# A maximum pass that runs seventeen rows ahead, with each block's exponential products ahead of its max row

## The chip, the cores and the metric

The kernel runs on one core of a Trainium2 chip. Five engines work side by side, each through its own list of instructions in the order written: PE (TensorE, matrix products into PSUM), DVE (VectorE), ACT (ScalarE), POOL (GpSimd) and SP (which here only issues DMAs). They wait for each other through semaphores. The metric is device time in microseconds (us): the median of the runs shown is 635.33.

## The reference, cut to what matters

```python
x = layernorm(x + attn(x))       # x: 2 x 1024 tokens x 128; 16 heads of 8, ALiBi bias
x = layernorm(x + ffn(x))        # ffn: a small attention over the batch of two, then a top-2 mixture of 8 experts

# attn, for each sequence and head
scores = q @ k.T / sqrt(8) - slope[h] * abs(i - j)
attn = softmax(scores, axis=-1)  # rows of 1024
out = attn @ v

# ffn, cut
probs = softmax(ln(hidden) @ router); top_p, top_i = top_k(probs, 2)
# tokens sorted by expert, capacity 640 each: gelu(x @ w1[e]) @ w2[e], weighted, added back
```

## The kernel before

The attention takes most of the time. It is cut into 32 units (`UNITS`): a unit m is two heads and half of a sequence's queries (512). A unit has two passes over the scores, eight blocks (`NB`) each.

The **max pass** gives every query row its maximum. A max row k = 8m + i is 128 queries against all 1024 keys: two products of 512 columns (`max_half`, line 786, products at L780) and a small one of 128 columns (L783) that adds the bias on the diagonal block. They fill a pair of PSUM banks; there are two pairs (`max_pair`, line 298), so max row k waits until DVE has reduced row k - 2 (`reduce_row`, line 1212, semaphore `mx_used`). When the eight rows of a unit are reduced, POOL splits the maxima into three bf16 parts (`split_max`, line 535), DVE transposes them (`swap_max`, line 1218), and SP stores them to DRAM and loads them back as three more rows of the unit's query operand (`load_max`, line 391).

The **exponential pass** computes the same scores again, transposed, with the maximum already taken off: for a block j two products (`exp_half`, line 806, one for each head; also at L780, told apart by their operands: `q_stacks,k_stacks` here, `k_stacks,q_stacks` in the max pass). Where the block lies on the diagonal, two small products at L783 stand with them; that is so for one of the two halves of a unit. Each product goes to a bank of a ring of three (`RING`, `ring_bank`, line 796), which ACT evicts with an exponential (`exponent`, line 1063, L1068; semaphores `ring_full` and `ring_read`). An entry n waits until entry n - 3 is evicted. ACT evicts the entries strictly in ring order.

After each half unit (four blocks) PE does the **value products** of four older blocks (`values`, line 813, 16 products of 256 columns at L822); this group is called V below.

In between stand the **late stages**: normalisation, projections, routing of the four chunks of tokens, chunk by chunk as their heads are finished. The table `AT` (line 82) says after how many halves a stage of a chunk comes, and `hooks(half)` lists the stages of a half. PE and ACT do them at the start of a half (`late`, lines 828 and 1077), DVE at its end (line 1258). Those on PE use the same ring: `T1` and `T2` (L842, L872) transpose a chunk, and ACT evicts the bank into `turned` with scale and bias (L1101, L1111); `RANK` (L885) waits for `hot_any`, the last thing that DVE's `ROUTE_B` makes (L1340). The halves of the table that matter here, counted from the end of the chunk's 16 halves: `T1` 10, `T2` 15, `ROUTE_A` 17, `ROUTE_B` 18, `RANK` 19; from `T2` on the stages of chunk 2, and all of chunk 3, stand in the tail behind the loop.

The main loop on PE (line 915) goes unit by unit. Before it, the 16 max rows of units 0 and 1 are computed; in it, row j of unit m is: the max row of unit m + 2, then the two exponential products of unit m. Ahead of row 0 PE waits for the unit's maxima (`max_loaded`) and for the operands of unit m + 2 (`loaded`). DVE's loop (line 1358) runs over the same rows: the reduction of row j of unit m + 2, at j = 2 the swap of unit m + 1, and at j = 3 and 7 the late stages of the half.

Of the kernel before, what the change touches and what calls it, by code (L numbers as in the profile page):

```python
# [18 lines left out]
NB = N // P  # L19
NT = S * NB  # L20
HALF = N // 2
QUARTER = N // 4
RING = 3
WIDE_RING = 7
TURN_COLS = 32
GROUP = 4
# [3 lines left out]
PARTS = 3  # L30
# [5 lines left out]
SLOTS = 4  # L36
# [12 lines left out]
UNITS = CHUNKS * UNITS_C  # L49
# [95 lines left out]
def loads_by(m):  # L145

    return sum(5 - 4 * (k == 0) + (k % UNITS_C < SLOTS) for k in range(m % SLOTS, m + 1, SLOTS))

def body(nc, t):  # L150

    with ExitStack() as ctx:
# [85 lines left out]
        ld_w, ld_bias, ld_const, ld_slopes = sem("ld_w"), sem("ld_bias"), sem("ld_const"), sem("ld_slopes")  # L238
# [475 lines left out]
        def _(pe):  # L714
# [71 lines left out]
            def max_half(m, i, h):  # L786

                k, slot, e = NB * m + i, m % SLOTS, i // 4
                if h == 0 and k >= 2:
                    pe.wait_ge(mx_used, k - 1)  # L790
                mm = scores(max_pair(k)[:, h, :], q_stacks[0:K_MAX, slot, P * i:P * (i + 1)],
                            k_stacks[0:K_MAX, slot, e, HALF * h:HALF * (h + 1)], m, e, i, (m // UNITS_C) % 2 == h)
                if h == 1:
                    mm.then_inc(mx_full, 1)
# [101 lines left out]
            pe.wait_ge(x_kept[3], 1)  # L896
            pe.wait_ge(first_loaded, 16 * 3 * PARTS)
            pe.wait_ge(loaded[0], 16 * TABLES)
            for m in range(2):
                if m == 1:  # L900
                    pe.wait_ge(loaded[1], 16 * loads_by(1))
                for i in range(NB):
                    if m == 0 and i == 1:
                        pe.wait_ge(qf_ready, 4)
                        pe.wait_ge(v_kept, 3)
                    if m == 0 and i == GROUP:
                        pe.wait_ge(loaded_direct, 16 * 3 * PARTS)
                    for h in range(2):
                        max_half(m, i, h)
                    first_work(NB * m + i)  # L910
            pe.wait_ge(ld_slopes, 16)
            pe.wait_ge(late_kept, 5)
            pe.wait_ge(qf_ready, 8)

            for m in range(UNITS):
                for group in range(2):
                    for stage, c in hooks(2 * m + group):
                        late(stage, c)
                    for j in range(GROUP * group, GROUP * (group + 1)):
                        if j == 0:  # L920
                            pe.wait_ge(max_loaded[m % SLOTS], 16 * turn_of(m))
                            if m + 2 < UNITS:
                                pe.wait_ge(loaded[(m + 2) % SLOTS], 16 * loads_by(m + 2))
                        if m + 2 < UNITS:
                            for h in range(2):
                                max_half(m + 2, j, h)
                        for e in range(2):
                            exp_half(m, j, e)
                    if group == 1:
                        values(m, 0)  # L930
                    elif m > 0:
                        values(m - 1, 1)
# [232 lines left out]
        def _(dve):  # L1165
# [92 lines left out]
            def late(stage, c):  # L1258
# [86 lines left out]
                if stage == SLOT:  # L1345
# [9 lines left out]
                                      ALU.add).then_inc(slots_ready, 1)  # L1355
                    dve.wait_ge(slots_ready, c + 1)

            for m in range(-2, UNITS):
                for i in range(NB):
                    if m + 2 < UNITS:  # L1360
                        reduce_row(m + 2, i)
                    if i == 2 and 0 <= m + 1 < UNITS:
                        swap_max(m + 1)
                    if i % GROUP == GROUP - 1 and m >= 0:
                        for stage, c in hooks(2 * m + i // GROUP):
                            late(stage, c)
# [147 lines left out]
```

## Time and profile before

| | |
|---|---|
| runs | 634.46, 635.33, 636.42 us; median 635.33 |
| profiled execution | 632.58 us, span from first to last instruction 630.7 |
| busy in the span | PE 524.3 (83%), DVE 397.6 (63%), ACT 344.0 (55%), POOL 215.4 (34%) |
| main loop | 46 to 455 us; TensorE clock granted in full from 49 on |
| tail and experts | 455 to 631 us |

PE's matrix products overlap by a part of their length, so a busy PE is no sign that it never waits; starts of products are the better thing to read. A steady unit takes 12.17 us in two halves, 6.16 for the one with the diagonal blocks and 6.01 for the other.

### The profile page before, as it was taken

The numbers are of one execution on the slowest core, as the hardware profiler recorded it, in microseconds if no ns is written. First come the engines' busy times: TensorE is split into PE (matmuls) and PEld (weight loads), VectorE is DVE, ScalarE is ACT, GpSimd is POOL, SyncE is SP. The second block draws the span as 40 slices with busy tenths as digits, with TensorE's granted clock in tenths as the row PEclk, the third lists the DMA queues.
The fourth block names the chain that finished last, engine by engine and source line by source line (L and its number), as shares of the span: only waits on it lengthen the run. The fifth ranks groups of instructions, "written<-read, shape, count | busy, mean of one in ns | idle before, by whom it ended". The sixth has DMA issues, their size and how long they took to land.

```text
span 630.7 us, 11471 instructions
## 1 busy us (share of the span) xinstructions
PE 524.3 (83%) x4355; PEld 286.0 (45%) x4355; DVE 397.6 (63%) x654; ACT 344.0 (55%) x669; POOL 215.4 (34%) x394
## 2 busy tenths in 40 slices
PE   6579999999999999999999999998913306999930
PEld 4234444444444545444454444444512305888720
DVE  2598777777988677898758799876074321232227
ACT  4147666676768667667767665776802101323304
POOL 4635643111034161036314004710415150445440
PEclk9699999999999999999999999999955556999985
DMA  6632352223223222212212122200101002434124
GB/s 154 165 86 83 69 140 82 78 95 101 93 68 100 75 95 88 85 49 68 66 41 63 40 79 72 66 23 2 41 11 34 0 17 65 130 98 128 50 92 127
DMA packets 46999, 47.61 MB, mean 75 GB/s; under 512 B 12941, under 2 KB 36671, under 8 KB 46946
## 3 DMA queue, kind: packets, MB, share of 16 engines
q1 hardware_dynamic: 38610, 31.68, 17.7%
q0 software_dynamic: 5488, 12.73, 6.8%
q10 hardware_dynamic: 2848, 2.49, 1.3%
q8 instruction: 33, 0.54, 0.4%
q14 instruction: 20, 0.16, 0.1%
HBM read 31.42 MB, written 16.06 MB: 75 GB/s over the span
## 4 chain that ended last, share of the span: by engine, by line
PE 70%; DVE 16%; DMA 6%; issue 2%; ACT 2%; POOL 2%; SPq 0%; ACTq 0%; POOLq 0%; DVEq 0%
PE ps L780 31%; PE ps L822 16%; DVE row_max L1215 7%; PE ps L953 6%; PE ps L965 5%; PE ps L783 4%; PE ps L848 2%; DMA k_stacks<-k_dram 1%; DMA max_dram<-max_turned 1%; DVE heads L1267 1%; DMA k_dram<-parts 1%; DVE x_tok L1420 1%; PE ps L866 1%; PE ps L836 1%; PE ps L942 1%
## 5 line engine op out<-in xcount | busy, mean ns | idle before, releaser
L1215 DVE TENSOR_REDUCE row_max<-ps 128x1 f32<-128x1024 f32 x256 | 296.8, 1212 | 86.9 <-PE ps L780 44.3
L1068 ACT ACTIVATE probs<-ps 128x512 f32<-128x512 f32 x512 | 268.0, 608 | 86.0 <-PE ps L783 46.6
L780 PE MATMUL ps<-k_stacks,q_stacks 96*128 96x512 bf16 x512 | 164.0, 388 | 13.9 <-DVE row_max L1215 6.1
L780 PE MATMUL ps<-q_stacks,k_stacks 99*128 99x512 bf16 x512 | 160.8, 381 | 1.6 <-ACT probs L1068 1.6
L822 PE MATMUL ps<-probs,v_unit 128*32 128x256 f32 x2048 | 123.6, 382 | 0.0
L783 PE MATMUL ps<-distance,slope_eye 128*128 128x128 bf16 x512 | 113.4, 221 | 0.0
L780 PEld LDWEIGHTS ps<-k_stacks,q_stacks 96*128 96x128 bf16 x512 | 43.8, 99 | 94.9 <-DVE row_max L1215 36.0
L822 PEld LDWEIGHTS ps<-probs,v_unit 128*32 128x32 f32 x2048 | 60.1, 109 | 53.6 <-ACT probs L1068 10.3
L780 PEld LDWEIGHTS ps<-q_stacks,k_stacks 99*128 99x128 bf16 x512 | 48.8, 98 | 50.3 <-ACT probs L1068 12.7
L783 PEld LDWEIGHTS ps<-distance,slope_eye 128*128 128x128 bf16 x512 | 50.5, 99 | 25.6 <-issue 2.1
L1136 ACT ACTIVATE probs<-ps 128x640 f32<-128x640 f32 x32 | 22.5, 704 | 67.8 <-PE ps L953 67.8
L705 POOL DMA_INDIRECT yt<-prod_mix,y_to x40 | 38.9, 972 | 50.3 <-DVE prod_mix L1389 40.3
L532 POOL COPY v_unit<-v_all 128x128 f32<-128x128 f32 x32 | 9.2, 295 | 135.8 <-PE ps L822 135.8
L541 POOL TENSOR_TENSOR max_parts<-row_max,no_bits 128x8 bf16<-128x8 f32 x32 | 6.6, 205 | 118.2 <-DVE row_max L1215 118.1
L669 POOL DMA_INDIRECT xd<-row_of,slot_u x32 | 32.0, 1000 | 20.6 <-issue 11.4
L953 PE MATMUL ps<-probs,w 128*128 128x320 f32 x128 | 38.0, 452 | 1.2 <-DVE probs L1377 1.2
L965 PE MATMUL ps<-w,probs 128*128 128x128 f32 x280 | 32.4, 275 | 0.0
L965 PEld LDWEIGHTS ps<-w,probs 128*128 128x128 f32 x280 | 31.8, 192 | 0.0
L1376 DVE COPY columns<-probs 128x10 f32<-128x10 f32 x8 | 1.3, 166 | 44.8 <-PE ps L942 44.8
L953 PEld LDWEIGHTS ps<-probs,w 128*128 128x128 f32 x128 | 23.9, 199 | 12.3 <-ACT probs L1136 3.3
L942 PE MATMUL ps<-ident,probs 128*128 128x128 f32 x40 | 6.3, 292 | 16.7 <-DMA probs<-xd 16.7
L1387 DVE CAST y_to<-columns 128x5 uint32<-128x5 f32 x7 | 1.2, 172 | 23.8 <-PE ps L965 23.8
(183 smaller groups left out, 411.4 us busy)
## 6 DMA issues: line engine op xcount, KB each, us to landing
k_stacks<-k_dram SPq DMA_DIRECT2D x62, 144.0 KB
q_stacks<-q_dram SPq DMA_DIRECT2D x62, 72.0 KB
k_stacks<-in_c_alibi_k SPq DMA_DIRECT2D x32, 96.0 KB
w<-in_w SPq DMA_DIRECT2D x12, 256.0 KB, 2.9
xd<-blank POOLq DMA_DIRECT2D x8, 325.0 KB, 2.7
probs<-xd SPq DMA_DIRECT2D x8, 325.0 KB, 3.7
out_dram<-out_t SPq DMA_DIRECT2D x16, 128.0 KB
yt<-zeros POOLq DMA_DIRECT2D x4, 512.0 KB, 3.0
```

Of the source, the lines that this page charges most:

```text
L669: pool.indirect_dma_start(out=xd, out_offset=bass.IndirectOffsetOnAxis(ap=slot_u[c][:, k, j:j + 1], axis=0), in_=row_of[k][:, TC * c + j, ...
L705: pool.indirect_dma_start(out=yt, out_offset=bass.IndirectOffsetOnAxis(ap=y_to[u][:, a:a + 1], axis=0), in_=y_out[u][:, a, :], in_offset=N ...
L780: mm = pe.matmul(out, lhs, rhs, start=True, stop=not on_diagonal)
L783: mm = pe.matmul(out[:, a:a + P], slope_eye[:, head_of(m, e), :], distance[:], start=False, stop=True)
L822: mm = pe.matmul(ps_o[32 * c:32 * c + 32, :], v_unit[:, m % SLOTS, j, c // 2, :], probs[:, (NB * m + j) % KEPT, QUARTER * c:QUARTER * (c + ...
L848: mm = pe.matmul(out[:, (j % 2) * QKV:(j % 2 + 1) * QKV], turned[:, b, j * P:(j + 1) * P], wq_t[:], start=True, stop=True)
L942: mm = pe.transpose(ps[:, a // 4, (a % 4) * P:(a % 4 + 1) * P], x_in[u][:, a, 0:D], ident[:])
L953: mm = pe.matmul(ps[:, 2 + 2 * (f % 2) + h, 0:CAP // 2], w1[u][:, f * P:(f + 1) * P], x_in_t[u][:, h * CAP // 2:(h + 1) * CAP // 2], start ...
L965: mm = pe.matmul(ps[:, 6 + a // 4, (a % 4) * P:(a % 4 + 1) * P], act_t[u][:, f, a * P:(a + 1) * P], w2[u][:, f, :], start=(f == 0 and a % ...
L1068: act.activation(probs[:, k % KEPT, HALF * e:HALF * (e + 1)], ps[:, ring_of(n), :], ACT.Exp).then_inc(ring_read, 1)
L1136: act.activation(act_t[u][:, f, :].rearrange("p (h n) -> p h n", h=2), ps[:, 2 + 2 * (f % 2):4 + 2 * (f % 2), 0:CAP // 2], ACT.Gelu).then_ ...
L1215: dve.tensor_reduce(row_max[:, m % 2, i:i + 1], max_pair(k).rearrange("p a n -> p (a n)"), AX.X, ALU.max).then_inc(mx_used, 1)
```

## The change

A constant `LEAD` = 2 x 8 + 1 = 17 is new. Before the loop PE computes 17 max rows, not 16. In the loop a row is now: the two exponential products of row k = 8m + j, then the max row k + 17. In between a half's last exponential row and V there is thus a max row now, and behind V (and the late stages) the first exponential row comes next. The wait for a unit's operands moves into the new `max_row`, in front of the unit's first max row; the wait for the maxima stays in front of the first exponential row. DVE reduces one row ahead of its loop, and row k + 17 in it, so that every swap and every late stage on DVE stands one reduction later. ACT, POOL and SP keep their order.

```diff
+LEAD = 2 * NB + 1
...
-            for m in range(2):
-                if m == 1:
-                    pe.wait_ge(loaded[1], 16 * loads_by(1))
-                for i in range(NB):
...
-                    for h in range(2):
-                        max_half(m, i, h)
-                    first_work(NB * m + i)
-            pe.wait_ge(ld_slopes, 16)
+            def max_row(k):
+
+                m, i = k // NB, k % NB
+                if m > 0 and i == 0:
+                    pe.wait_ge(loaded[m % SLOTS], 16 * loads_by(m))
+                for h in range(2):
+                    max_half(m, i, h)
+
+            for k in range(LEAD):
...
+                if k == 2 * NB:
+                    pe.wait_ge(ld_slopes, 16)
...
+                max_row(k)
+                first_work(k)
...
                         if j == 0:
                             pe.wait_ge(max_loaded[m % SLOTS], 16 * turn_of(m))
-                            if m + 2 < UNITS:
-                                pe.wait_ge(loaded[(m + 2) % SLOTS], 16 * loads_by(m + 2))
-                        if m + 2 < UNITS:
-                            for h in range(2):
-                                max_half(m + 2, j, h)
                         for e in range(2):
                             exp_half(m, j, e)
+                        if NB * m + j + LEAD < NB * UNITS:
+                            max_row(NB * m + j + LEAD)
...
+            for k in range(LEAD - 2 * NB):
+                reduce_row(k // NB, k % NB)
             for m in range(-2, UNITS):
                 for i in range(NB):
-                    if m + 2 < UNITS:
-                        reduce_row(m + 2, i)
+                    k = NB * m + i + LEAD
+                    if k < NB * UNITS:
+                        reduce_row(k // NB, k % NB)
```

PE at the first `T1` (L842, at 206 us), before: exponential products of the last row, V, the transposes, then a max row (`k_stacks,q_stacks`) and an exponential row (`q_stacks,k_stacks`).

```order
L780 MATMUL ps<-q_stacks,k_stacks 128x512
L783 MATMUL ps<-distance,slope_eye 128x128
L822 MATMUL ps<-probs,v_unit 32x256 x16
L842 MATMUL ps<-ident,l 128x128 x4
L780 MATMUL ps<-k_stacks,q_stacks 128x512 x2
L783 MATMUL ps<-distance,slope_eye 128x128
L780 MATMUL ps<-q_stacks,k_stacks 128x512 x2
```

The same place of the changed kernel (its lines stand one further).

```order
L781 MATMUL ps<-q_stacks,k_stacks 128x512
L784 MATMUL ps<-distance,slope_eye 128x128
L781 MATMUL ps<-k_stacks,q_stacks 128x512 x2
L784 MATMUL ps<-distance,slope_eye 128x128
L823 MATMUL ps<-probs,v_unit 32x256 x16
L843 MATMUL ps<-ident,l 128x128 x4
L781 MATMUL ps<-q_stacks,k_stacks 128x512 x2
```

A max row has moved from behind the transposes to ahead of V, and the exponential row follows the transposes at once.

PE at the first `RANK` (L885 and L889, at 267 us), before, with `hot_any` from DVE as its operand.

```order
L822 MATMUL ps<-probs,v_unit 32x256 x16
L885 MATMUL ps<-hot_any,before 128x32
L889 MATMUL ps<-hot_any,ones 128x24
L889 MATMUL ps<-hot_any,ones 128x16
L889 MATMUL ps<-hot_any,ones 128x8
L780 MATMUL ps<-k_stacks,q_stacks 128x512
```

The same place of the changed kernel, from the max row ahead of V on.

```order
L781 MATMUL ps<-k_stacks,q_stacks 128x512
L784 MATMUL ps<-distance,slope_eye 128x128
L781 MATMUL ps<-k_stacks,q_stacks 128x512
L823 MATMUL ps<-probs,v_unit 32x256 x16
L886 MATMUL ps<-hot_any,before 128x32
L890 MATMUL ps<-hot_any,ones 128x24
L890 MATMUL ps<-hot_any,ones 128x16
L890 MATMUL ps<-hot_any,ones 128x8
L781 MATMUL ps<-q_stacks,k_stacks 128x512 x2
```

Here too the max row stands ahead of V; `hot_any` comes from a DVE whose reductions are those of the next fence.

DVE where the max pass begins, before: the bias of the values, then reductions (`row_max`) and the first two swaps (`max_turned`).

```order
L1197 TENSOR_TENSOR v_all<-ps,bias_all 128x16x8 x16
L1215 TENSOR_REDUCE row_max<-ps 128x1 x11
L1223 STREAM_TRANSPOSE max_turned<-max_parts 128x32
L1215 TENSOR_REDUCE row_max<-ps 128x1 x8
L1223 STREAM_TRANSPOSE max_turned<-max_parts 128x32
```

The same in the changed kernel.

```order
L1200 TENSOR_TENSOR v_all<-ps,bias_all 128x16x8 x16
L1218 TENSOR_REDUCE row_max<-ps 128x1 x12
L1226 STREAM_TRANSPOSE max_turned<-max_parts 128x32
L1218 TENSOR_REDUCE row_max<-ps 128x1 x8
L1226 STREAM_TRANSPOSE max_turned<-max_parts 128x32
```

Twelve reductions stand ahead of the first swap where eleven stood; from there on the two lists run alike, so each swap and each late stage has one reduction more ahead of it.

## Rows read from the trace of the kernel before

**Rows 1.** The page's chain that ended last, shares of the span by engine.

```profile
PE 70%; DVE 16%; DMA 6%; issue 2%; ACT 2%; POOL 2%; SPq 0%; ACTq 0%; POOLq 0%; DVEq 0%
```

**Rows 2.** Timeline of PE, a steady unit: start, length, what, count (k_stacks,q_stacks: max row).

```profile
150.04 0.60 PE L780 MATMUL ps<-k_stacks,q_stacks 96*128 96x512 bf16 x2
...
156.22 0.61 PE L780 MATMUL ps<-k_stacks,q_stacks 96*128 96x512 bf16 x2
...
156.72 0.60 PE L780 MATMUL ps<-q_stacks,k_stacks 99*128 99x512 bf16 x2
157.15 0.59 PE L780 MATMUL ps<-k_stacks,q_stacks 96*128 96x512 bf16 x2
...
158.20 0.61 PE L780 MATMUL ps<-k_stacks,q_stacks 96*128 96x512 bf16 x2
...
159.33 0.61 PE L780 MATMUL ps<-k_stacks,q_stacks 96*128 96x512 bf16 x2
...
160.36 1.93 PE L822 MATMUL ps<-probs,v_unit 128*32 128x256 f32 x32
162.22 0.60 PE L780 MATMUL ps<-k_stacks,q_stacks 96*128 96x512 bf16 x2
```

**Rows 3.** Timeline of DVE, the same unit; in brackets its idle time before.

```profile
156.92 3.49 DVE L1215 TENSOR_REDUCE row_max<-ps 128x1 f32<-128x1024 f32 x3 [1.55 <-PE ps L783]
```

**Rows 4.** The page's groups: busy us, mean ns of one, idle before.

```profile
L1215 DVE TENSOR_REDUCE row_max<-ps 128x1 f32<-128x1024 f32 x256 | 296.8, 1212 | 86.9 <-PE ps L780 44.3
L1068 ACT ACTIVATE probs<-ps 128x512 f32<-128x512 f32 x512 | 268.0, 608 | 86.0 <-PE ps L783 46.6
```

**Rows 5.** Timeline of PE, the last half, which has no max rows.

```profile
447.00 1.93 PE L822 MATMUL ps<-probs,v_unit 128*32 128x256 f32 x32
448.86 0.39 PE L780 MATMUL ps<-q_stacks,k_stacks 99*128 99x512 bf16 x1
```

**Rows 6.** Timeline of PE at the first turned copy.

```profile
206.03 0.66 PE L842 MATMUL ps<-ident,l 128*128 128x128 f32 x4
206.53 0.60 PE L780 MATMUL ps<-k_stacks,q_stacks 96*128 96x512 bf16 x2
```

**Rows 7.** Timeline of ACT at the same place.

```profile
206.73 0.78 ACT L1101 ACTIVATE turned<-ps,ln_columns 128x512 f32<-128x512 f32 x1 [1.59 <-PE ps L842]
207.44 4.20 ACT L1068 ACTIVATE probs<-ps 128x512 f32<-128x512 f32 x8
```

**Rows 8.** Timeline of PE, an exponential row stretched by the ring.

```profile
78.35 0.73 PE L780 MATMUL ps<-q_stacks,k_stacks 99*128 99x512 bf16 x2
```

**Rows 9.** Timeline of ACT at the same place.

```profile
78.00 3.08 ACT L1068 ACTIVATE probs<-ps 128x512 f32<-128x512 f32 x6
```

**Rows 10.** Timelines of PE at the first units and at both RANKs.

```profile
46.08 0.63 PE L780 MATMUL ps<-q_stacks,k_stacks 99*128 99x512 bf16 x1
...
54.63 0.39 PE L780 MATMUL ps<-k_stacks,q_stacks 96*128 96x512 bf16 x1
...
92.18 1.93 PE L822 MATMUL ps<-probs,v_unit 128*32 128x256 f32 x32
95.37 0.39 PE L780 MATMUL ps<-k_stacks,q_stacks 96*128 96x512 bf16 x1 [1.25 <-DMA q_stacks<-max_dram]
...
265.04 1.93 PE L822 MATMUL ps<-probs,v_unit 128*32 128x256 f32 x32
267.46 0.19 PE L885 MATMUL ps<-hot_any,before 128*128 128x32 bf16 x1 [0.49 <-DVE hot_any L1340]
...
373.77 0.19 PE L885 MATMUL ps<-hot_any,before 128*128 128x32 bf16 x1 [0.72 <-DVE hot_any L1340]
```

**Rows 11.** Timeline of DVE ahead of the first RANK.

```profile
267.21 0.20 DVE L1340 TENSOR_TENSOR hot_any<-hots 128x32 bf16<-128x32 f32 x1
```

**Rows 12.** Timeline of SP: loads of the maxima of units 0 and 4.

```profile
42.70 0.74 SPq L397 DMA_DIRECT2D q_stacks<-max_dram  x1
...
93.07 0.72 SPq L397 DMA_DIRECT2D q_stacks<-max_dram  x1
```

More of the change, by code:

```diff
@@ L898, in _ @@
             pe.wait_ge(loaded[0], 16 * TABLES)
-            for m in range(2):
-                if m == 1:
-                    pe.wait_ge(loaded[1], 16 * loads_by(1))
-                for i in range(NB):
[L903 to L907, printed above, removed]
-                    for h in range(2):
-                        max_half(m, i, h)
-                    first_work(NB * m + i)
-            pe.wait_ge(ld_slopes, 16)
+            def max_row(k):
[5 more added lines that the diff above has]
+            for k in range(LEAD):
+                if k == 1:
+                    pe.wait_ge(qf_ready, 4)
+                    pe.wait_ge(v_kept, 3)
+                if k == 2 * NB:
+                    pe.wait_ge(ld_slopes, 16)
+                if k == GROUP:
+                    pe.wait_ge(loaded_direct, 16 * 3 * PARTS)
+                max_row(k)
+                first_work(k)
             pe.wait_ge(late_kept, 5)
```

## The prediction

> **What bounds the kernel now.** I read the chain that ended last first: 70% of the span lies on PE [rows 1], so a microsecond counts only where PE waits or does more. Next came the PE timeline of a steady unit, in halves of four rows. PE never rests there for long: a half is four max rows (0.50 us each from first product to the exponential product: 156.22 to 156.72), four exponential rows (two products, 0.43) and then the value products V (1.86 from 160.36 to 162.22) [rows 2]. Four rows without waiting would take 4 x (0.50 + 0.43) = 3.72; from 156.22 to V at 160.36 pass 4.14. The difference is visible: rows 1 and 2 are 0.93 apart, row 3 starts at 158.20, 0.12 late, row 4 at 159.33, 0.20 late, and the rest (0.10) stands between the last product and V. Both late rows wait for DVE: the first reduction of that half starts at 156.92 and row 3, which reuses its PSUM pair, starts 1.28 later; reductions follow each other every 1.14, (3.49 - 1.212) / 2 [rows 3, 4]. This half has no diagonal block in its exponential products. Where there is one, two small products make a row 1.05 long and the two waits vanish; the half takes 6.16 (150.04 to 156.22), the other 6.00 [rows 2]. So there are 32 halves with waits of 0.32 each, 10 us in all, and 32 without.
>
> **The change, part by part.**
>
> *The steady halves: 0.* On PE the chain of max row, exponential row, max row, exponential row is the same as before; what moves is V (and the late stage behind it), which now stands behind one more max row. Before, a half is V, M1 E1 M2 E2 M3 E3 M4 E4; now V, E1 M2 E2 M3 E3 M4 E4 M5. I start the clock at V's end in a half without diagonal. M2 ends at 0.43 + 0.50 = 0.93; DVE starts 0.20 later (156.92 against 156.72, where M1 ends), at 1.13. M4, which needs that pair back, may start at 1.13 + 1.28 = 2.41; PE is there at 2.30, so it waits 0.11. M5 needs the next one: 2.41 + 1.14 = 3.55, PE is there at 2.41 + 0.93 = 3.34: 0.21. The sum is 0.32, as before; two waits have moved by one row. DVE has a row more to do while V runs, and a row less after it. The price rests on V behind a max row costing what it costs behind an exponential row. The trace has no such pair; the nearest rows are V followed by an exponential row, 1.86 from 447.00 to 448.86, the same as V before a max row [rows 2, 5]. I take 0; a hundredth either way in each of 60 halves gives -0.6 to +0.6.
>
> The Trainium skill has a rule on such gaps: Perfetto Trace Analysis, section Optimization Strategy, says that the same gap repeating on the engine that should be saturated can mean that there isn't enough SBUF or PSUM for the next tile. The change leaves two PSUM pairs for max rows, so by that rule the gap stays (0); by what running further ahead suggests it would go (-10, the first rival). The trace agrees with the page so far as the gap ends when a pair comes free; no run here has a third pair.
>
> *The two turned copies: +1.4.* ACT evicts the bank of a late stage in the order of the program, ahead of the next row's exponentials. The eviction with scale and bias is the long one: PE's transposes start at 206.03, the next product at 206.53; ACT starts at 206.73, 0.20 after their end, and its next exponential at 207.44, 0.71 later [rows 6, 7]. Before, the max row M1 (0.49) stands between the transposes and E1, so the first exponential product was done at 206.53 + 0.49 + 0.22 = 207.24 and ready at 207.44 at the earliest: nothing was lost. Now E1 follows at once, ready 0.42 after the transposes' end, and ACT is free at 0.91. Three ring banks are all that the exponentials have: E2's second product waits for the bank of E1's first, free about 0.69 after its eviction starts (78.35 + 0.73 - 0.38 = 78.70 for the product, 78.00 for the eviction [rows 8, 9]). That is 0.91 + 0.69 = 1.60, where PE would be at 0.43 + 0.50 + 0.22 = 1.15, or with a diagonal at 0.55 + 0.50 + 0.27 = 1.32: 0.45 or 0.28 late. In a half without a diagonal 0.2 of it falls into the wait for DVE; I take 0.25 there and 0.3 (rounded) with one. The code has five such places in the loop (T1 of three chunks, T2 of two, three without a diagonal): 3 x 0.25 + 2 x 0.3 = 1.35. Bounds: 0 if DVE's waits hide all, 5 x 0.45 = 2.3 if none. The plain copies (projections, scores) last less, and I leave them at 0.1 in all.
>
> *The routing product: +1.0.* RANK on PE stands behind V and waits for hot_any, the end of DVE's second routing part. V ends at 265.04 + 1.86 = 266.90, hot_any at 267.41, RANK starts at 267.46 [rows 10, 11]; the second place waits 0.72 [rows 10]. Now DVE does one reduction more (1.14) before that part, and PE one max row more (0.50) before V. The wait grows by 1.14 - 0.50 = 0.64. The first routing part stands one reduction later too, and shortens the waits of the half before by about 0.1; I take 0.5, twice. Bounds: 0.3 and 0.64 each. The other DVE stages (reciprocals, SLOT, norms) push the next reductions as before, only M4 and M5 in place of M3 and M4: 0, with -0.1 to +0.4.
>
> *The first units: +0.1.* Three things, of which the last swallows the others. The swap of the maxima of unit 0 stands one reduction later on DVE, so the load at 42.70 moves to 43.84; from the issue of such a load to the product that waited for it 2.30 passed at unit 4 (93.07 to 95.37), which gives 46.14, where the first exponential product stands at 46.08: +0.1 [rows 10, 12]. The first V has M5 ahead of it while DVE is behind: M4 waited until 54.63, so M5 may go 1.14 later, at 55.77, and PE is there at 55.57: +0.2 [rows 10]. But at 95.37 PE waited 1.25 for the maxima of unit 4 [rows 10], loaded at 93.07 [rows 12]. That wait ends at a landing, whatever came before. The max row behind it now runs before V, which gives back up to 0.5. Against this, that row's own load (unit 6) is now wanted some 3 us sooner, just ahead of the V at 92.18, and the loads behind unit 3's exponentials start 0.4 later with them. The exponential row that started at 95.87 starts between 95.4 and 96.3. I take +0.1, bounds -0.5 and +0.5. Elsewhere the loads of a unit are wanted one V (1.86) earlier; nothing but the first units waits for one now.
>
> *The end: -0.1.* The last max rows are reduced a little sooner and the score stage behind them with it. The tail and the experts are untouched.
>
> Sum: 0 + 1.35 + 0.1 + 1.0 + 0.1 - 0.1 = +2.4 us (rounded). The profiled execution took 632.58 (span 630.7), the median of the runs shown is 635.33; I put the difference on the median: **637.7**, 0.4% slower. A measurement of this kernel can tell about 0.3%, 1.9 us, from no change.
>
> **The rivals.**
>
> *Faster: the row behind V gives DVE a head start that lasts.* Then the two waits of 0.32 in the 32 halves go: -10 + 2.4, 627.5. For it: DVE rests about 1.3 in every half, and PE works meanwhile. Against: it rests just as long after the change, since the spacing of the max rows grows by the same V; a reduction every 1.14 against a row of 0.93 falls behind again by row 4. It decides if row 4 of a half without diagonal starts without a wait. 5%.
>
> *No change: the late terms are hidden.* If the landing at unit 4 gives the full 0.5 back, DVE's waits cover the turned copies (0.2 each instead of 0.27) and RANK waits 0.3 more rather than 0.5, then -0.5 + 1.0 + 0.6 = about +1.1; with the steady halves a hundredth better +0.5: 635.8. For it: the loop has 10 us of waiting in which a delay can vanish. Against: half of the places stand in halves with a diagonal, which have no such wait. 34%.
>
> *Slower still: the exponentials' ring becomes a bound in steady halves.* Now E4 comes 0.2 sooner after E1 than before, and its second product needs E3's first eviction: E1's first is ready at 0.42, the fifth starts at 0.42 + 4 x 0.49 = 2.4 (spacing (3.08 - 0.608) / 5 [rows 4, 9]), its bank is free at 3.07, and PE is there at 3.12. That is 0.05 to spare, and 0.2 more hides behind M5's wait. In the 15 halves in which ACT also copies an output (0.25) nothing is left; 0.1 to 0.25 there gives +1.5 to +4: 639 to 642. 11%.
>
> **How the numbers follow.** Forecast 50%, no change 34%, worse 11%, head start 5%. The range goes from 634.6 (the landing and the small bounds below no change) to 640.3 (turned copies unhidden, some ring waits); about 1 in 10 lies on either side. Slower by over 0.3% is the worse case and most of the forecast, 0.57; faster by over 0.3% the head start and a little, 0.07; the rest, 0.36, stays within.
>
> **What would show it.** Right: in halves without diagonal the late rows are the third and fourth max row after V, with the same 0.32, and the period stays 6.00 and 6.16; RANK waits 1.0 to 1.3; after each turned copy the second exponential row stretches by 0.3 or more; PE no longer shows 1.25 at 95. Wrong: a period other than these by more than 0.03, a PE wait for a load of a unit, or a DVE rest that is shorter than before.

## The result, and the profile after

The changed kernel takes 637.42 us in the median of 8 runs (636.85 to 639.32); the kernel before, run beside it, 635.05 (634.46 to 636.42). The ratio is 1.0042, with a 95% interval of 1.0026 to 1.0058: 0.4% slower. Its profiled execution took 639.28 (span 637.2).

The chain that ended last still lies on PE, as in [rows 1].

```profile
PE 69%; DVE 16%; DMA 4%; ACT 4%; issue 3%; POOL 1%; ACTq 1%; another core or an unknown queue 1%; SPq 0%; POOLq 0%; DVEq 0%
```

PE's longest waits in the main loop (us in total, times, longest). In the same view of the kernel before, the routing product waited 1.2 in two places, and a wait of 1.3 for `q_stacks<-max_dram` stood in the list.

```profile
PE ps L781 <- DVE row_max L1218: 3.2, 5, 1.2
PE ps L886 <- DVE hot_any L1343: 2.3, 2, 1.2
PE ps L781 <- ACT probs L1071: 1.5, 1, 1.5
```

A steady first half of a unit without diagonal, timeline of PE (start, length, what), to set beside [rows 2], and DVE's reductions in it, beside [rows 3].

```profile
144.89 0.61 PE L781 MATMUL ps<-q_stacks,k_stacks 99*128 99x512 bf16 x2
145.33 0.60 PE L781 MATMUL ps<-k_stacks,q_stacks 96*128 96x512 bf16 x2
...
146.26 0.59 PE L781 MATMUL ps<-k_stacks,q_stacks 96*128 96x512 bf16 x2
...
147.31 0.60 PE L781 MATMUL ps<-k_stacks,q_stacks 96*128 96x512 bf16 x2
...
147.81 0.59 PE L781 MATMUL ps<-q_stacks,k_stacks 99*128 99x512 bf16 x2
148.44 0.60 PE L781 MATMUL ps<-k_stacks,q_stacks 96*128 96x512 bf16 x2
...
149.03 1.93 PE L823 MATMUL ps<-probs,v_unit 128*32 128x256 f32 x32
150.90 0.39 PE L781 MATMUL ps<-q_stacks,k_stacks 99*128 99x512 bf16 x1
```

```profile
146.02 3.49 DVE L1218 TENSOR_REDUCE row_max<-ps 128x1 f32<-128x1024 f32 x3 [1.46 <-PE ps L784]
```

The four max rows stand 0.93, 1.05 and 1.13 apart: the third is 0.12 late, the fourth 0.20, and V, now ahead of an exponential row, takes 1.87 where it took 1.86. The half lasts 6.01.

The second half of a unit looks the same up to its last max row, which is the first row of a new unit.

```profile
114.35 0.60 PE L781 MATMUL ps<-q_stacks,k_stacks 99*128 99x512 bf16 x2
...
116.77 0.39 PE L781 MATMUL ps<-k_stacks,q_stacks 96*128 96x512 bf16 x1
...
117.27 0.60 PE L781 MATMUL ps<-q_stacks,k_stacks 99*128 99x512 bf16 x2
117.99 0.59 PE L781 MATMUL ps<-k_stacks,q_stacks 96*128 96x512 bf16 x2
...
118.56 1.93 PE L823 MATMUL ps<-probs,v_unit 128*32 128x256 f32 x32
120.43 0.39 PE L781 MATMUL ps<-q_stacks,k_stacks 99*128 99x512 bf16 x1
```

From the exponential row to that max row pass 0.72, not 0.63 (147.81 to 148.44 above): it is 0.28 late, and the half, from 114.35 to 120.43, lasts 6.08 or 6.09. Where the row waits, one sees it at the weight loads (PEld). The first line is this row, the second the row at 148.44; in brackets the idle time before and what ended it.

```profile
117.95 0.13 PEld L781 LDWEIGHTS ps<-k_stacks,q_stacks 96*128 96x128 bf16 x2 [0.47 <-issue]
```

```profile
148.43 0.11 PEld L781 LDWEIGHTS ps<-k_stacks,q_stacks 96*128 96x128 bf16 x2 [0.41 <-DVE row_max L1218]
```

The kernel before has this instruction as often (28 times between 57 and 440), but on a product that stands behind V and is free to go: from V to it pass 1.87 (154.35 to 156.22), as to a row without it.

The first turned copy, PE and ACT, answers [rows 6, 7].

```profile
207.05 0.66 PE L843 MATMUL ps<-ident,l 128*128 128x128 f32 x4
207.55 0.60 PE L781 MATMUL ps<-q_stacks,k_stacks 99*128 99x512 bf16 x2
...
208.58 0.88 PE L781 MATMUL ps<-q_stacks,k_stacks 99*128 99x512 bf16 x2
```

```profile
207.75 0.78 ACT L1104 ACTIVATE turned<-ps,ln_columns 128x512 f32<-128x512 f32 x1 [2.10 <-PE ps L843]
208.43 2.54 ACT L1071 ACTIVATE probs<-ps 128x512 f32<-128x512 f32 x5
```

The second exponential row behind the transposes takes 0.88 where others take 0.60, and it already starts 0.11 late: the first one starts at 207.55, a steady row is 0.92 or 0.93 long, and this one stands 1.03 later. With a ring of three it needs the bank of the copy, and the copy ends at 208.53. The two routing products answer [rows 10].

```profile
266.42 1.93 PE L823 MATMUL ps<-probs,v_unit 128*32 128x256 f32 x32
269.51 0.19 PE L886 MATMUL ps<-hot_any,before 128*128 128x32 bf16 x1 [1.16 <-DVE hot_any L1343]
...
377.26 0.19 PE L886 MATMUL ps<-hot_any,before 128*128 128x32 bf16 x1 [1.16 <-DVE hot_any L1343]
```

And the unit at which PE waited 1.25 in [rows 10] goes through without a wait, V's start and the exponential product behind it:

```profile
94.07 1.93 PE L823 MATMUL ps<-probs,v_unit 128*32 128x256 f32 x32
95.94 0.39 PE L781 MATMUL ps<-q_stacks,k_stacks 99*128 99x512 bf16 x1
```

The two profiled executions are 6.7 us apart, the medians 2.4. The loop (up to the last half's first product, 448.86 and 452.12) accounts for 3.26. The rest lies in the tail, whose code is the same. In the windows below (of before, then of after) the columns are busy us and instructions of PE, PEld, DVE, ACT and POOL, then the granted clock of TensorE, share and GB/s of the DMA.

```profile
525.00:530.00 5.00, 3.82 (x10) 2.25 (x9) 1.01 (x2) 0.70 (x1) 0.00 (x0) 0.50 0.27 67
530.00:535.00 5.00, 5.00 (x30) 4.02 (x29) 1.01 (x2) 2.11 (x3) 0.00 (x0) 0.96 0.01 3
```

```profile
530.00:535.00 5.00, 5.00 (x10) 3.23 (x11) 0.00 (x0) 1.24 (x2) 0.00 (x0) 0.50 0.25 67
535.00:540.00 5.00, 5.00 (x33) 4.18 (x33) 1.01 (x2) 1.59 (x3) 0.00 (x0) 0.92 0.00 0
```

The experts' first product starts at 526.62 and at 529.80, and the TensorE clock is granted in full (2.4 GHz, up from 1.2) from about 530 in the one, from about 536 in the other. From the last half's first product to the end it takes 181.9 in the profile of before, and 183.3 to 186.4 in the thirteen others of this case: the profile of before is the shortest of all there. So I compare loops by their own starts, and totals by medians.

### The profile page after: what moved, and what is told of

The parts are those of the page before. It is cut to its first block, busy times and chain, and to the rows that moved or that the text cites. A ratio compares the mean times of both kernels' runs of the same rounds, so it can differ in the third digit from the quotient of the medians.

```text
span 637.2 us, 11499 instructions
## 1 busy us (share of the span) xinstructions
PE 527.7 (83%) x4355; PEld 288.2 (45%) x4355; DVE 398.4 (63%) x654; ACT 339.1 (53%) x669; POOL 215.3 (34%) x394
## 4 chain that ended last, share of the span: by engine, by line
PE 69%; DVE 16%; DMA 4%; ACT 4%; issue 3%; POOL 1%; ACTq 1%; another core or an unknown queue 1%; SPq 0%; POOLq 0%; DVEq 0%
PE ps L781 30%; PE ps L823 16%; DVE row_max L1218 7%; PE ps L956 6%; PE ps L968 5%; PE ps L784 4%; ACT probs L1071 2%; DMA k_stacks<-k_dram 1%; PE ps L849 1%; DVE heads L1270 1%; DVE x_tok L1426 1%; PE ps L867 1%; PE ps L837 1%; PE ps L945 1%; POOL xd L670 1%
## 5 line engine op out<-in xcount | busy, mean ns | idle before, releaser
L1071 ACT ACTIVATE probs<-ps 128x512 f32<-128x512 f32 x512 | 264.1, 620 | 82.2 <-PE ps L784 45.5
L781 PE MATMUL ps<-q_stacks,k_stacks 99*128 99x512 bf16 x512 | 164.7, 384 | 2.6 <-ACT probs L1071 1.5
L781 PEld LDWEIGHTS ps<-k_stacks,q_stacks 96*128 96x128 bf16 x512 | 45.6, 99 | 75.7 <-DVE row_max L1218 20.8
```

The source lines that it names most:

```text
L781: mm = pe.matmul(out, lhs, rhs, start=True, stop=not on_diagonal)
L1071: act.activation(probs[:, k % KEPT, HALF * e:HALF * (e + 1)], ps[:, ring_of(n), :], ACT.Exp).then_inc(ring_read, 1)
```

## The experiments

A half is counted here from its first exponential product to the next half's. This table, worked out from those starts, holds the halves on which the verdicts rest; the last line leaves out halves 0 to 8, of which 0, 1 and 7 differ from run to run. T halves below are the five behind a T1 or T2 (26, 31, 42, 47, 58), RANK halves the two that end with a RANK (34 and 50).

| half | before | after | e1 | e2 | e3 | e4 |
|---|---|---|---|---|---|---|
| 11 (second half, no diagonal) | 6.01 | 6.09 | 6.08 | 6.09 | 6.01 | 6.01 |
| 19 (second half, diagonal) | 6.15 | 6.20 | 6.20 | 6.20 | 6.15 | 6.15 |
| 26 (T1) | 8.69 | 8.87 | 8.87 | 8.69 | 8.87 | 8.69 |
| 31 (T2) | 7.06 | 7.27 | 7.27 | 7.12 | 7.27 | 7.07 |
| 34 (its end: RANK) | 7.30 | 7.79 | 6.57 | 7.80 | 7.88 | 6.65 |
| 35 (behind it) | 6.01 | 6.07 | 6.42 | 6.07 | 6.00 | 6.34 |
| 7 (before unit 4) | 7.34 | 6.09 | 6.09 | 6.09 | 9.24 | 7.49 |
| half 9 to half 63 | 346.8 | 350.0 | 348.1 | 348.9 | 348.9 | 345.7 |

**e1: the routing term.** DVE's late stages of a half ahead of its last reduction.

```diff
+                    if i % GROUP == GROUP - 1 and m >= 0:
+                        for stage, c in hooks(2 * m + i // GROUP):
+                            late(stage, c)
                     k = NB * m + i + LEAD
                     if k < NB * UNITS:
                         reduce_row(k // NB, k % NB)
...
-                    if i % GROUP == GROUP - 1 and m >= 0:
-                        for stage, c in hooks(2 * m + i // GROUP):
-                            late(stage, c)
```

> The changed kernel, but on DVE the late stages of a half stand ahead of the half's last reduction, as many reductions behind the maxima as in the kernel before. Theory (the routing term is the order on DVE: one reduction of 1.14 us more ahead of hot_any): the waits of RANK for hot_any fall from 1.1 to 1.2 us to 0.1 or less, as PE now has a max row (0.5) more ahead of them than in the kernel before, where they were 0.49 and 0.72; the two halves with RANK get 1.0 shorter together, the loop ends 1.0 to 2.0 us sooner than in the changed kernel (the other late stages on DVE delay a max row that now comes after V, as before), the median falls to about 636. Rival (the wait comes from PE's side or from V's new place): RANK still waits 1.1 or more and the loop ends where it did.

Median 636.72; ratio to the kernel before 1.0029 (1.0011 to 1.0047). RANK follows V at once:

```profile
265.79 1.93 PE L823 MATMUL ps<-probs,v_unit 128*32 128x256 f32 x32
267.66 0.19 PE L886 MATMUL ps<-hot_any,before 128*128 128x32 bf16 x1
```

The two halves shrink by 2.46 in all (1.0 was expected), the two behind them give 0.48 back, and the loop is 2.0 shorter than after's. The theory holds; the edit even takes away what RANK waited in the kernel before.

**e2: the turned copies.** T1 and T2 ahead of V on PE.

```diff
-                        late(stage, c)
+                        if stage not in (T1, T2):
+                            late(stage, c)
...
+                    for stage, c in hooks(2 * m + group + 1):
+                        if stage in (T1, T2):
+                            late(stage, c)
                     if group == 1:
                         values(m, 0)
```

> The changed kernel, but on PE the transposes T1 and T2 stand ahead of the value products V of the half before (ACT's order is the same), so that 1.9 us of V lie between the transposes and the exponential products that wait for ACT. Theory (ACT's copy of the transposes, 0.71 us long, stretches the next exponential row by way of the ring): the five halves with T1 or T2 get back to the periods of before, 0.2 shorter each, 1.0 in all, the loop ends 1.0 us sooner, median about 636.4. Rival (the copy is not the cause, the transposes merely cost more where they stand): those five halves stay 0.2 longer than before.

Median 637.17; 1.0029 (1.0014 to 1.0045). PE, then ACT, at the first copy:

```profile
205.02 0.60 PE L843 MATMUL ps<-ident,l 128*128 128x128 f32 x4
205.55 1.93 PE L823 MATMUL ps<-probs,v_unit 128*32 128x256 f32 x32
...
208.35 0.59 PE L781 MATMUL ps<-q_stacks,k_stacks 99*128 99x512 bf16 x2
```

```profile
205.66 0.78 ACT L1108 ACTIVATE turned<-ps,ln_columns 128x512 f32<-128x512 f32 x1
```

The copy now lies beside V, the second exponential row takes 0.59, and the five T halves take 8.69, 7.12, 8.85, 6.99 and 7.84 (before: 8.69, 7.06, 8.84, 6.91, 7.83). The second and fourth keep 0.06 and 0.08: they are second halves, with the price that e3 looks at. The loop is 1.1 shorter, 0.9 of it in the T halves and 0.25 in the five halves ahead of them, in which the transposes now stand ahead of V. The medians can't carry this by themselves: 637.17 and 637.42 differ by less than their intervals.

**e3: the two waits.** The wait for a unit's operands one exponential row earlier.

```diff
-                if m > 0 and i == 0:
+                if m > 0 and i == 0 and k < LEAD:
                     pe.wait_ge(loaded[m % SLOTS], 16 * loads_by(m))
...
+                        if j == NB - 1 and m + 3 < UNITS:
+                            pe.wait_ge(loaded[(m + 3) % SLOTS], 16 * loads_by(m + 3))
                         for e in range(2):
                             exp_half(m, j, e)
```

> The changed kernel, but within the loop the wait for a unit's operands stands ahead of the exponential row in front of the unit's first max row, not on that max row itself. The loads have landed at least 1 us before in either place. In the changed kernel each second half is 0.07 longer than before (6.08 for 6.01 without diagonal, 6.20 for 6.16 with), and in them it is the last max row, the first of a unit, that starts late by 0.29 where the prediction's recurrence has 0.21. Theory (two waits on one product, of which one is still open, cost 0.07): those halves go back to 6.01 and 6.16, the loop ends 1.1 us sooner than in the changed kernel, median about 636.3. Rival (the odd half is longer for what DVE, POOL or the ring do in it): they stay at 6.08 and 6.20.

The steady second halves are back at 6.01 and 6.15, and DVE releases the weights directly, as in the first halves:

```profile
119.82 0.11 PEld L781 LDWEIGHTS ps<-k_stacks,q_stacks 96*128 96x128 bf16 x2 [0.42 <-DVE row_max L1220]
```

From half 9 on the loop is 1.1 shorter, as the theory has it. But the median is 638.80, 1.0046 (1.0024 to 1.0068), no better than after. My text said that the operands had landed at least 1 us before. For unit 6 they had not: PE waited 1.63 for them, and half 7 took 9.24.

```profile
PE ps L781 <- DMA k_stacks<-k_dram: 1.6, 1, 1.6
```

**e7: the two waits, the other way round.** A second wait, complete from the start, on every max row that had only one.

```diff
                     pe.wait_ge(loaded[m % SLOTS], 16 * loads_by(m))
+                elif k >= LEAD:
+                    pe.wait_ge(ld_slopes, 16)
```

> The changed kernel, with one more wait on every max row of the loop that had only the one for DVE; its semaphore (a constant's load) is complete long before. Theory (on a product with two waits the one for DVE stands as an instruction of its own, and the weights are loaded only behind it, 0.07 later): the first halves of units without diagonal go from 6.01 to 6.08 as well, the last row ahead of V then starting 0.28 late; second halves stay at 6.08 and 6.20, first halves with diagonal stay or gain up to 0.05; 1 to 2 us more than the changed kernel from half 9 to half 63 (350.0). Rival (the cost belongs to the wait for loads, or to the first row of a unit): 350.0, first halves 6.01.

The first halves without diagonal go from 6.01 to 6.08 (half 16), those with diagonal from 6.16 to 6.21 (half 10); the second halves don't move. Within half 16 the rows that don't wait for DVE stand where they stood (0.44 and 1.37 behind the half's first product in both kernels), second wait or not. The weight load of a row that waits shows "issue" now in first halves too:

```profile
147.56 0.13 PEld L781 LDWEIGHTS ps<-k_stacks,q_stacks 96*128 96x128 bf16 x2 [0.48 <-issue]
```

From half 9 on the loop takes 351.0, 0.9 more than after's: just under the 1 to 2 expected, since the RANK waits shrink from 2.3 to 1.9 as PE comes later. The rival falls: the price belongs to a second wait on a product that waits, not to loads or to a unit's first row. The median of four runs, 641.86 (1.0104, interval 1.0057 to 1.0151), is higher than the loop explains.

**e5 and e6: the two halves of the change.** e5 leaves LEAD at 16 and turns the order; e6 takes LEAD = 17 and leaves the order.

```diff
-LEAD = 2 * NB + 1
+LEAD = 2 * NB
```

```diff
-                        for e in range(2):
-                            exp_half(m, j, e)
                         if NB * m + j + LEAD < NB * UNITS:
                             max_row(NB * m + j + LEAD)
+                        for e in range(2):
+                            exp_half(m, j, e)
```

> One half of the change: the exponential products stand ahead of their max row, but the max pass runs sixteen rows ahead, as in the kernel before. A unit's first max row is then the first one behind V, which never waits for DVE. Theory (turned copies and routing follow from the order in a row, the 0.07 of each second half from a unit's first row being the last ahead of V): the halves with T1 or T2 are 0.2 longer than before, RANK waits 1.1 to 1.2 at both places, but the second halves keep 6.01 and 6.16; from the first product of half 9 to that of half 63 it takes 2.0 us more than the kernel before (346.8), where the changed kernel takes 3.2 more; median 637.0. Rival (the 0.07 comes with the new order itself): 3.2 more, 6.08 and 6.20.

> The other half of the change: the max pass runs seventeen rows ahead, but a max row stands ahead of its exponential products, as before. A unit's first max row is then the fourth behind V, which waits 0.20 for DVE in halves without diagonal. Theory: no turned copy and no routing term (waits of RANK 0.5 and 0.7), but 0.07 in the second halves without diagonal (6.08) and 0 to 0.05 in those with; 0.6 to 1.2 us more than before from half 9 to half 63, and the wait of 1.25 for the maxima of unit 4 is back; median 636.0. Rival (the 0.07 comes with the order): second halves as before, 0 more, median 635.4.

e5: the T halves are 0.97 longer than before in all, the RANK halves 1.16, and the second halves keep 6.01 and 6.15, all as expected. The loop from half 9 takes 351.0, not 348.8: 1.9 more come in halves 59 and 60, which I hadn't seen. With 16 rows and this order the last max row of all stands last in half 59 (0.52 longer). DVE's score stage comes behind its reduction, ACT's exponential of the scores behind that, and ACT evicts nothing meanwhile (it rests 4.37 for DVE, before 3.35): the eighth exponential product of half 60 waits 2.09 for it (before: 1.56). The V behind it ran at a granted clock of 0.50 (from 438 to 440; before it was 1.00) and took 3.29 instead of 1.93.

```profile
437.52 0.61 PE L781 MATMUL ps<-q_stacks,k_stacks 99*128 99x512 bf16 x1 [2.09 <-ACT probs L1072]
438.06 3.29 PE L823 MATMUL ps<-probs,v_unit 128*32 128x256 f32 x32
```

e5's median is 639.03, 1.0043 (1.0015 to 1.0071). e6: RANK waits 1.2 in all, as in the kernel before, the T halves are unchanged (0.1 in all), the second halves without diagonal take 6.08. So T and RANK come from the order, and the 0.07 from the seventeenth row, each alone. From half 9 the loop takes 348.5, 0.5 more than my upper end; halves 38 and 54 are 0.4 and 1.1 longer, in no other order of the rows, which stays unexplained, and halves 59 and 60 are 1.1 shorter, since the wait for ACT there falls to 0.62.

e6's median, 641.91, 1.0085 (1.0054 to 1.0115), lay far above what its loop explains, so I ran it once more.

> The kernel of the seventeen rows with a max row ahead of its exponential products, once more. In the first look at it the first transposes waited 8.4 us for the first load of the weights, where every other trace shows 5.1; the loop from half 9 to half 63 took only 1.7 us more than before, yet the median lay 5.4 above. If the first load was an accident of that run, the first exponential product stands at 45 to 47 us again and the median is 1 to 2 us above that of the kernel before; if the kernel itself brings it, 4 to 6 above, with the first exponential product at 49 or later. The second halves without diagonal take 6.08 either way.

Median 640.46, 1.0066 (1.0040 to 1.0091); the loop from half 9 takes 348.5 again. The wait of 8.4 for the first load did not come back (5.1 this time; my text is wrong in that every other trace shows 5.1, before has 6.2), but the first exponential product stands at 48.8, and half 7 takes 9.48. Against before the loop starts 2.7 us later here, 3.9 in the first run. One max row more than in either kernel stands ahead of it, 0.9 at the clock of that stretch. Most of the rest are waits for loads: for `k_stacks<-k_dram` 2.5 here and 1.1 in the first run (before 0.2), and for the first load 2.2 more in the first run. Why these land so late stays open.

**e4 and e8: all three edits.** e4 is e1, e2 and e3 together; e8 leaves unit 6's wait on the max row.

```diff
-                if m > 0 and i == 0 and k < LEAD:
+                if m > 0 and i == 0 and (k < LEAD or m == 6):
...
-                        if j == NB - 1 and m + 3 < UNITS:
+                        if j == NB - 1 and m + 3 < UNITS and m + 3 != 6:
```

> The edits of the three others together: DVE's late stages ahead of a half's last reduction, T1 and T2 ahead of V, the wait for a unit's operands on the exponential row in front. If the three terms (routing 1.05, turned copies 1.04, load wait 1.1) are independent, the loop ends 3.2 us sooner than in the changed kernel and with the kernel before, or up to 1 us ahead of it, since RANK waited 1.2 there: median 634 to 635. If they hide behind each other (a shorter half only lengthens the next wait), the loop ends less than 2 us sooner: median 635.5 or more.

> The kernel with all three edits (DVE's late stages ahead of a half's last reduction, T1 and T2 ahead of V, the wait for a unit's operands on the exponential row ahead), but for unit 6, whose operands land only just in time and for which PE waited 1.51 at 92 us, the wait stays on the max row. Theory: that half takes 6.09 to 6.6 where it took 7.49, the end of it then being set by the landing of the maxima of unit 4; all other halves as with the three edits; loop 0.5 to 1.4 sooner than there, median 634.0 to 634.5, 0.15 to 0.2% ahead of the kernel before. Rival (the loads of unit 6 or the maxima of unit 4 set that place whatever stands there): no gain over the three edits, median 635.0.

e4: median 635.01, 0.9993 (0.9972 to 1.0013), level with the kernel before. From half 9 the loop takes 345.7, 4.3 less than after's; the three edits alone gave 2.0, 1.1 and 1.1, together 4.2. The terms are independent. From half 9 on e4 is 1.1 ahead of before; half 7, where after had gained 1.25, takes 7.49 again (before 7.34). From its own first product to the last half it is thus 1.0 us shorter than before, 0.16%; the interval of the medians holds both this and no change. e8 shows that the place of that wait is not the cause: half 7 takes 7.64, and the max row waits as long. Its theory falls. Median 635.34, 0.9979 (0.9957 to 1.0001).

```profile
94.46 0.39 PE L781 MATMUL ps<-k_stacks,q_stacks 96*128 96x512 bf16 x1 [1.54 <-DMA k_stacks<-k_dram]
```

**e11 and e12: what unit 6 waits for.** From 82 to 91 POOL also issues four loads of expert weights, 256 KB each (`w<-in_w`). Two more kernels issue them at units 17 and 18 instead: e11 is e4 with that, e12 the kernel before.

```diff
-                if m in (2, 3):
-                    u = m - 2
+                if m in (17, 18):
+                    u = m - 17
```

> The kernel with all three edits (DVE's late stages ahead of a half's last reduction, T1 and T2 ahead of V, the wait for a unit's operands on the exponential row ahead), with the four loads of the first experts' weights (256 KB each, issued on POOL from 83 to 90 us) moved to units 17 and 18. Theory (the waits of 1.25 to 1.6 for the operands of unit 6 or the maxima of unit 4 are the share that these loads take of the DMA engines: unit 6's operands landed 9 to 10 us after the issue of their last load, those of unit 7 after 6.5): half 7 takes 6.0 to 6.2 where it took 7.49, with no wait for a DMA in the loop; median 1.3 us below that kernel, 633.7 on the scale on which the kernel before is 635.4, 0.3 to 0.4% ahead of it. Rival (the landing is set by something else, or the loads cost as much at unit 17): half 7 stays over 7, or another half takes the wait; median as with the three edits, 0.0 to 0.1% ahead.

> The kernel before, with the four loads of the first experts' weights moved to units 17 and 18 in the same way. Theory: its wait of 1.25 for the maxima of unit 4 goes, half 7 takes 6.0 to 6.1 where it took 7.34, nothing else changes; median 1.2 us below the kernel before, 0.2%. Rival: the wait stays, no gain.

SP's queue shows the difference: first e4, then e11. The load of the maxima is issued when their store has landed, 6.0 behind the store in e4, 2.5 in e11.

```profile
87.86 0.35 SPq L396 DMA_DIRECT2D max_dram<-max_turned  x1
93.88 0.72 SPq L398 DMA_DIRECT2D q_stacks<-max_dram  x1
```

```profile
87.58 0.35 SPq L396 DMA_DIRECT2D max_dram<-max_turned  x1
90.11 0.72 SPq L398 DMA_DIRECT2D q_stacks<-max_dram  x1
```

Half 7 takes 6.01 in both, and no wait for a DMA is left among PE's waits in the loop. e11: median 632.87, 0.9959 of the kernel before (0.9942 to 0.9975). e12: 634.35, 0.9971 (0.9949 to 0.9994). So e11 is faster than both kernels; the kernel before would gain more than half of that too: half 7 gives 1.33 in both, and from half 9 on e11 is another 1.1 ahead; by the ratios it is 0.29 of 0.41%.

**e9: the routing edit on the kernel before.** The diff of e1, with the reductions of before.

> The kernel before, with DVE's late stages ahead of a half's last reduction. The routing product waited 0.49 and 0.72 for DVE there already. Theory: both waits go, the halves behind them give 0.1 to 0.4 back, as with the same edit in the changed kernel; the loop ends 0.5 to 1.0 us sooner than before, median 634.5. Rival (reductions that stand behind the stages hold up max rows by as much): no gain, median 635.3.

Median 636.30, 0.9991 (0.9969 to 1.0014): no gain. The RANK halves shrink by 1.3 and give back 0.3, but at half 59 the score stage stands ahead of the last reduction, and the wider ring of the last halves opens late, as it needs the last reduction, on PE and on DVE:

```profile
432.99 1.93 PE L780 MATMUL ps<-q_stacks,k_stacks 99*128 99x512 bf16 x8 [2.43 <-DVE row_max L1215]
```

```profile
428.45 1.42 DVE L1289 TENSOR_TENSOR prod_mix<-qkv 128x256 f32<-128x256 f32 x4
...
431.63 1.22 DVE L1215 TENSOR_REDUCE row_max<-ps 128x1 f32<-128x1024 f32 x1
```

That costs 1.7, so both the theory (0.5 to 1.0 sooner) and its rival missed the place. With the changed kernel's seventeen rows the last reduction lies ahead of that stage, and e1 has no such wait (half 59: 5.67, before 5.65).

## Why the prediction was right, and where it was not

The forecast was 637.7, measured are 637.42. Term by term, from the starts of halves in the two traces:

| term | forecast | measured |
|---|---|---|
| all other halves, steady or with another late stage | +0.1 (steady 0, -0.6 to +0.6; plain copies 0.1) | +1.2 |
| turned copies, five halves | +1.35 | +1.05 |
| routing, two halves | +1.0 | +1.04 |
| first units, up to half 8 | +0.1 | +0.06 |
| end | -0.1 | -0.08 |
| sum | +2.4 | +3.3 |

*The steady halves* are where it failed. The working was right for first halves, to the hundredth: third and fourth row late by 0.12 and 0.20, 6.01. It took V behind a max row as the only doubt, and treated every max row as alike. But in a second half the last row, which waits for DVE, is the first of a unit, and the wait for the operands moves with it. The prediction named that wait only for the landing ("nothing but the first units waits for one now"), which is true, and missed that a wait that is long fulfilled isn't free on a product that waits for something else: 0.07 to 0.09 in each steady second half without diagonal, 0.03 to 0.06 with one, +1.3 over all second halves from half 9 on (T and RANK halves left out) against -0.1 in first halves. Its own test caught it: "a period other than these by more than 0.03". e3 takes it away, e7 adds it where it wasn't. The seventeenth row alone brings it (e6), the order alone does not (e5). Another of its signs of being wrong, a shorter rest of DVE, came too and meant nothing: DVE rests 0.09 to 0.12 less in halves without diagonal (1.46 above, 1.55 in [rows 3]), but 0.12 to 0.20 more in those with one.

*The turned copies* came by the path described: the copy 0.7 long, then a late second exponential row, and no wait that hides it all. The prediction counted only that row's second product, 0.45 late; at the first T1 its first product is 0.11 late and the row stretches by 0.28 more, 0.39 in all, of which DVE's waits hide 0.2 as forecast. Forecast were 0.25 and 0.3 a place, the halves grew by 0.18 to 0.26. In the two T2 halves 0.06 and 0.08 of that is the second wait; e2 takes away 0.15 to 0.20 a place, 0.9 in all.

*The routing* came as described: waits of 1.16 at both places, where 1.0 to 1.3 stood, and +0.49 and +0.56 for 0.5 each. e1 removes it.

*The first units* met their number by luck. The argument was that half 8 starts when the maxima of unit 4 have landed, whatever came before. They had landed at 94.99, and PE came at 95.94, too late to wait for them. Half 7 started 1.31 later than before, where 0.3 was forecast up to there, and gave 1.25 back. Of the 1.31, 1.10 come in halves 0 and 1: the granted clock was 0.50 from 48 to 50 and 0.73 from 50 to 52, before 0.71 and 1.00, and half 0 takes between 4.45 and 7.37 in the fourteen traces. Without these 1.10 half 8 would have started 0.9 to 1.0 sooner than before (an estimate from these times). e11 and e12 show that the landing in the kernel before was late because of other loads.

*The rivals.* The head start that lasts is refuted: the 0.32 of waiting stays in each half without diagonal. By the rule of the Trainium skill (Perfetto Trace Analysis, section Optimization Strategy) the gap should stay, since the buffers stay two; the trace agrees, 0.12 and 0.20. The ring as a bound in steady halves didn't come: e3 has 6.01 and 6.15 in them, with the new order. The rival of no change, +0.5, lies below the interval of the measured difference, which goes from 1.6 to 3.7.

The sum by measured terms is 3.3, and the medians differ by 2.4, as forecast. That the total is met to 0.3 us is luck: a term of +1.2 was missing, the copies were 0.3 too dear, the first units came out as they did by a late clock, and the medians lie 0.9 below the sum, within their scatter. What was right is the direction, the routing, and the path of the copies.

## What to carry to other kernels

When a wait moves, ask on which instruction it lands: here a wait that is always fulfilled cost nothing on a product that is free to go, and 0.03 to 0.09 us, in every unit, on one that still waits for something else. And when a loop is rotated, follow each engine's list past the places that come once (late copies, routing, the last row of a pass): here these cost 2.1 of 3.3 us, and each could be put back by moving one stage, not by undoing the rotation.

## What was not expected of the hardware

A second wait on a waiting product: the instruction that waits for DVE stands at 117.88, the weight load at 117.95 and the product at 117.99, 0.11 and 0.15 behind the end of the reduction (117.84). With one wait, load and product stand 0.05 and 0.06 behind it (148.38; 148.43 and 148.44). The Trainium skill (TensorE: Matmul & The Clock Gate, section Architectural detail: the array is 16× 32×32, not 1× 128×128) says that the queue can pull weight loads ahead of products in flight. The trace agrees for products that don't wait: the weights of the exponential product at 117.27 are loaded at 117.06, while the product of 117.05 runs.

```profile
117.06 0.10 PEld L781 LDWEIGHTS ps<-q_stacks,k_stacks 99*128 99x128 bf16 x1
```

In the rows that wait for DVE (148.43, 117.95) the load stands behind the reduction's end, never ahead.

A wait of much the same length can cost more than itself. In e3 PE rested 1.63 before 93.41, and the granted clock was then 0.56 and 0.59 for 4 us (most of that time at the lower level, 1.2 GHz); in e4 it rested 1.51 before 93.72, and the clock stayed at 1.00. The windows of e3, then e4, columns as above:

```profile
94.00:96.00 2.00, 2.00 (x20) 0.82 (x21) 1.23 (x1) 0.92 (x2) 0.35 (x2) 0.56 0.17 54
96.00:98.00 2.00, 2.00 (x25) 0.73 (x18) 0.00 (x0) 0.00 (x0) 0.00 (x0) 0.59 0.19 55
```

```profile
94.00:96.00 2.00, 2.00 (x29) 1.05 (x31) 1.14 (x1) 1.09 (x2) 0.63 (x4) 1.00 0.14 28
96.00:98.00 2.00, 2.00 (x26) 0.92 (x15) 0.21 (x2) 0.90 (x2) 0.00 (x0) 1.00 0.22 79
```

With this clock half 7 took 9.24 in the one and 7.49 in the other. The V behind the wait of 2.09 in e5 is a second case, and V behind the wait of 1.56 at the same place of the kernel before kept 1.00; what decides, no run here shows.
